# Softmax sums of an attention kernel: replicated over partitions by a DMA through DRAM instead of by GpSimd and TensorE

**Profile.** One profiled execution on the slowest core, in us unless ns is written; L12 is line 12 of the kernel. 1 busy time (PEld: TensorE's weight loads), 2 busy tenths in 40 slices (PEclk: granted clock), 3 DMA queues, 4 the chain that ended last, 5 costly groups with the idle time before them and its releaser, 6 DMA issues.

```text
span 591.9 us, 17197 instructions
## 1 busy us (share of the span) xinstructions
PE 563.3 (95%) x5128; PEld 510.7 (86%) x5128; DVE 520.5 (88%) x1752; ACT 495.8 (84%) x1545; POOL 435.7 (74%) x544
## 2 busy tenths in 40 slices
PE   3778999999999999999999999999999999999985
PEld 3678899999999999999999999999999999998863
DVE  5788999998899999889999989999998999988884
ACT  4368988889898888989889898988889889887882
POOL 4765888787778878777888777788777778875311
PEclk9899999999999999999999999999999999999999
DMA  6057666556766556676655667665566766645660
GB/s 213 0 117 176 144 143 152 145 146 163 178 144 158 139 144 155 158 178 142 163 146 134 160 155 179 144 166 145 134 157 153 179 149 160 148 117 141 150 158 36
DMA packets 52971, 86.85 MB, mean 147 GB/s; under 512 B 10256, under 2 KB 11792, under 8 KB 52880
## 3 DMA queue, kind: packets, MB, share of 16 engines
q1 hardware_dynamic: 52736, 85.50, 58.7%
q10 hardware_dynamic: 144, 0.26, 0.1%
HBM read 10.23 MB, written 8.39 MB: 31 GB/s over the span
## 4 chain that ended last, share of the span: by engine, by line
PE 90%; DVE 4%; ACT 3%; issue 2%; DMA 1%; POOL 1%; DVEq 0%; ACTq 0%; POOLq 0%
PE d_ps L776 45%; PE pt_ps L842 18%; PE s_ps L830 12%; PE o_ps L866 10%; PE d_ps L851 2%; PE d_ps L802 2%; ACT probs L685 2%; DMA xt<-in_x_dram 1%; ACT h L642 0%; DVE s_ps L513 0%; DVE qk_s L464 0%; DVE h1t_s L450 0%; DVE attn L535 0%; POOL rs L306 0%; DVE st L470 0%
## 5 line engine op out<-in xcount | busy, mean ns | idle before, releaser
L685 ACT ACTIVATE probs<-s_ps,nmax 128x256 f32<-128x256 f32 x512 | 238.3, 474 | 44.0 <-DVE nmax L513 42.5
L513 DVE CUSTOM_DVE_ANT_0 s_ps<-s_ps,far 128x256 f32<-128x256 f32 x512 | 206.2, 447 | 33.8 <-PE s_ps L830 33.0
L842 PE MATMUL pt_ps<-ident,probs 128*128 128x128 f32 x1024 | 154.0, 273 | 6.9 <-ACT probs L685 5.0
L842 PEld LDWEIGHTS pt_ps<-ident,probs 128*128 128x128 f32 x1024 | 117.4, 140 | 10.6 <-ACT probs L685 9.7
L830 PE MATMUL s_ps<-qk_st 128*128 128x256 f32 x512 | 113.0, 302 | 0.4 <-ACT probs L685 0.4
L685 ACT ACTIVATION_READ_ACCUMULATOR probs<-s_ps,nmax 128x1 f32 x512 | 103.8, 203 | 0.0
L830 PEld LDWEIGHTS s_ps<-qk_st 128*128 128x128 f32 x512 | 78.2, 190 | 25.4 <-issue 24.9
L296 POOL TENSOR_TENSOR qk_s<-qk_f,qk_s 128x512 fp32r<-128x512 f32 x60 | 77.1, 1284 | 26.9 <-DVE qk_s L458 26.9
L522 DVE COPY probs_t<-pt_ps 128x512 f32<-128x512 f32 x128 | 85.5, 668 | 3.7 <-PE pt_ps L842 3.7
L695 ACT ACTIVATE probs_t<-pt_ps 128x512 f32<-128x512 f32 x128 | 77.5, 605 | 5.4 <-PE pt_ps L842 5.2
L513 DVE DVE_READ_ACCUMULATOR2_ANT nmax<- 128x1 f32 x512 | 70.9, 139 | 0.0
(11 more groups left out here) (76 smaller groups left out, 1049.2 us busy)
## 6 DMA issues: line engine op xcount, KB each, us to landing
qk_st<-qk_s SPq DMA_DIRECT2D x512, 128.0 KB, 2.4
xt<-in_x_dram SPq DMA_DIRECT2D x32, 256.0 KB, 3.3
out_dram<-x SPq DMA_DIRECT2D x32, 256.0 KB, 2.6
adj_nat<-in_adj_dram ACTq DMA_DIRECT2D x1, 256.0 KB, 3.8
w_in<-in_L_gnn_weight_dram SPq DMA_DIRECT2D x1, 256.0 KB, 3.9
w_in<-in_L_gnn_Wq_dram SPq DMA_DIRECT2D x1, 256.0 KB, 5.7
w_in<-in_L_gnn_Wk_dram SPq DMA_DIRECT2D x1, 256.0 KB, 6.7
w_in<-in_L_gnn_Wv_dram SPq DMA_DIRECT2D x1, 256.0 KB, 6.3
```

Source lines behind the costliest of these rows:

```text
L513: last = nc.vector.tensor_tensor_reduce(bank[:, c, :], bank[:, c, :], far[:, c, :], 1.0, BIG, ALU.add, ALU.min, nmax[:, b.slot(2), h, c:c ...
L685: last = nc.scalar.activation(probs[:, h % 4, c, :], s_ps[h % S_BANKS][:, c, :], ACT.Exp, bias=nmax[:, b.slot(2), h, c:c + 1], scale=-1.0, ...
L842: last = nc.tensor.transpose(pt_ps[h % 2][:, d, P * c:P * (c + 1)], probs[:, h % 4, c, P * d:P * (d + 1)], ident[:, :])
```

**Timings so far.**

- median of 3 runs: 593.5 us (593.28 to 596.29)
- profiled execution: its time, its span: 594.53 us, 591.9 us
- TensorE matmuls, share of the span busy: 95%
- VectorE, ScalarE, GpSimd: 88%, 84%, 74%
- granted TensorE clock: 0.997
- DMA, mean rate: 147 GB/s

**Reference program.**

```python
h = relu(layernorm(x));  x = x + (adj @ h) @ W0 + b0
h = relu(layernorm(x))
q, k, v = h @ Wq + bq, h @ Wk + bk, h @ Wv + bv          # 8 heads of 32
s = q @ k.T / sqrt(32) + (1 - adj) * -1e9                # per head
out = softmax(s) @ v                                      # per head, then joined
x = x + out @ Wo + bo
```

**Modification.** The reciprocals are written into the first 16 columns of a 128x128 `zinv` (in the order quad member, group, chunk), transposed once, and moved by ScalarE to `zrow` (16 x 128). One DMA writes `zrow` to a DRAM scratch `zd`, a second reads it back into `zt`, each row broadcast to 32 partitions. SyncE issues both between the first four and the last twelve stack DMAs of the next batch; the stack of a batch moves to the following step's code. The transposition of the sums moves from head 2 to head 0. The banks of `transpose_h1` and `aggregate` are exchanged, with the waits that belong to them.

```diff
-        zinv = sb("zinv", [P, C, H])
-        zrep = sb("zrep", [P, C, H, HD])
+        zinv = sb("zinv", [P, P])
+        zrow = sb("zrow", [H * C, P])
+        zd = nc.dram_tensor("zd", [2, J, G * C * P], f32, kind="Internal").ap()
...
+            def sums_out(b):
+                wait(sp, zrow_ready, b.count(1, 1))
+                wait(sp, zt_in, b.count(16, -16))
+                sp.dma_start(zd[b.slot(2), :, :].rearrange("j (e p) -> (j e) p", p=P),
+                             zrow[:, :]).then_inc(zd_out, 16)
+            def sums_back(b):
+                wait(sp, zd_out, b.count(16, 16))
+                wait(sp, attn_f, b.count(1, 0))
+                sp.dma_start(zt[:, :, :].rearrange("p g n -> p (g n)"),
+                             zd[b.slot(2), :, :].unsqueeze(1).broadcast_to([J, HD, G * C * P])).then_inc(zt_in, 16)
...
             def step(b, n):                       # SyncE
+                if has(n, 1):
+                    stack(b.plus(1), range(0, 1))
+                if has(n, -1):
+                    sums_out(b.plus(-1))
                 if has(n, -2):
                     store(b.plus(-2))
+                if has(n, -1):
+                    sums_back(b.plus(-1))
+                if has(n, 1):
+                    stack(b.plus(1), range(1, J))
                 if has(n, 5):
...
                     load_x(nxt)
-                if has(n, 2):
-                    stack(b.plus(2))
...
-            def replicate_sums(b):                # GpSimd, first in its step
-                wait(pool, zinv_ready, b.count(1, 1))
-                wait(pool, zt_mm, b.count(1, 0))
-                nc.gpsimd.tensor_tensor(
-                    zrep[:, :, :, :].rearrange("p c h d -> p (c h) d"),
-                    zinv[:, :, :].rearrange("p c h -> p (c h)").unsqueeze(2).broadcast_to([P, C * H, HD]),
-                    ones[:, :].unsqueeze(1).broadcast_to([P, C * H, HD]), ALU.mult).then_inc(zrep_ready, 1)
...
             def normalise(b):
-                wait(dve, zt_ready, b.count(1, 1))
+                wait(dve, zt_in, b.count(16, 16))
...
-            def move_yt(b, bank=1):
+            def move_yt(b, bank=0):
-            def move_h1t(b, bank=0):
+            def move_h1t(b, bank=1):
+            def move_sums(b):
+                wait(act, zt_mm, b.count(1, 1))
+                wait(act, zd_out, b.count(16, 0))
+                nc.scalar.activation(zrow[:, :], d_ps[0][0:H * C, 0, 0:P], ACT.Copy).then_inc(zrow_ready, 1)
...
                         move_probs(b, 0)          # ScalarE, h == 0
+                    if h == 0 and has(n, -1):
+                        move_sums(b.plus(-1))
...
-                    if h == 3 and has(n, -1):
-                        move(b.plus(-1), zt[:, :, :], d_ps[0], zt_mm, attn_f, zt_ready)
...
-            def aggregate(b, bank=1):
+            def aggregate(b, bank=0):
-            def transpose_h1(b, bank=0):
+            def transpose_h1(b, bank=1):
...
             def transpose_sums(b):
-                wait(pe, zrep_ready, b.count(1, 1))
-                for g in range(G):
-                    for c in range(C):
-                        last = nc.tensor.transpose(
-                            d_ps[0][:, g, P * c:P * (c + 1)],
-                            zrep[:, c, HG * g:HG * (g + 1), :].rearrange("p h d -> p (h d)"), ident[:, :])
-                last.then_inc(zt_mm, 1)
+                wait(pe, zinv_ready, b.count(1, 1))
+                nc.tensor.transpose(d_ps[0][:, 0, 0:P], zinv[:, :], ident[:, :]).then_inc(zt_mm, 1)
...
+                    if h == 0 and has(n, -1):     # TensorE
+                        if has(n, 1):
+                            wait(pe, v_ready, b.count(1, 2))
+                        else:
+                            wait(pe, zrow_ready, b.count(1, -1))
+                        transpose_sums(b.plus(-1))
                     if h == 0 and has(n, 2):
-                        wait(pe, v_ready, b.count(1, 2))
-                        transpose_h1(b.plus(2))
-                    if h == 1 and has(n, 3):
                         if has(n, -2):
                             wait(pe, x2_ready, b.count(1, -1))
                         else:
                             wait(pe, qk_full[1], b.count(1, 2))
+                        transpose_h1(b.plus(2))
+                    if h == 1 and has(n, 3):
+                        if has(n, -1):
+                            wait(pe, zrow_ready, b.count(1, 0))
+                        else:
+                            wait(pe, v_ready, b.count(1, 2))
                         aggregate(b.plus(3))
...
                     if h == 2 and has(n, -1):
-                        transpose_sums(b.plus(-1))
                         weighted(b.plus(-1), 1)
...
                     if h == 4 and has(n, 3):
-                        if has(n, -1):
-                            wait(pe, zt_ready, b.count(1, 0))
-                        else:
-                            wait(pe, h1t_f, b.count(1, 3))
+                        wait(pe, yt_f, b.count(1, 4))
                         graph_product(b.plus(3))
```

More of the change, by code:

```diff
@@ L90, in gnn_attention_kernel @@
         eps = sb("eps", [P, C])
-        ones = sb("ones", [P, 1])
         adj_nat = sb("adj_nat", [P, C, N])
@@ L180, in gnn_attention_kernel @@
         pt_out = [sem("pt_out0"), sem("pt_out1")]
-        pv_mm, zinv_ready, zrep_ready, zt_mm, zt_ready = map(
-            sem, ("pv_mm", "zinv_ready", "zrep_ready", "zt_mm", "zt_ready"))
+        pv_mm, zinv_ready, zt_mm, zrow_ready, zd_out, zt_in = map(
+            sem, ("pv_mm", "zinv_ready", "zt_mm", "zrow_ready", "zd_out", "zt_in"))
         attn_f, attn_hi, attn_lo = sem("attn_f"), sem("attn_hi"), sem("attn_lo")
@@ L236, in store, with stack @@
                 sp.dma_start(rows(out[b.index(), :, :]), x2[:, b.slot(2), :, :]).then_inc(stored[b.slot(2)], 16)
-            def stack(b):
+            def sums_out(b):
[8 more added lines that the diff above has]
+                             zd[b.slot(2), :, :].unsqueeze(1).broadcast_to([J, HD, G * C * P])).then_inc(zt_in, 16)
+            def stack(b, quads=range(J)):
                 p = b.slot(2)
                 wait(sp, qk_lo[1], b.count(1, 1))
-                for j in range(J):
+                for j in quads:
                     for r in range(4):
@@ L258, in fill @@
                 load_x(Batch(4))
-                for u in range(2):
-                    stack(Batch(u))
+                stack(Batch(0))
             def step(b, n):
+                if has(n, 1):
+                    stack(b.plus(1), range(0, 1))
+                if has(n, -1):
+                    sums_out(b.plus(-1))
                 if has(n, -2):
                     store(b.plus(-2))
+                if has(n, -1):
+                    sums_back(b.plus(-1))
+                if has(n, 1):
+                    stack(b.plus(1), range(1, J))
                 if has(n, 5):
@@ L290, in _ @@
             nc.gpsimd.memset(eps[:, :], EPS)
-            nc.gpsimd.memset(ones[:, :], 1.0).then_inc(ident_ready, 1)
+            nc.gpsimd.memset(zinv[:, :], 1.0).then_inc(ident_ready, 1)
             pool.wait_ge(ident_ready, 2)
@@ L378, in step @@
             def step(b, n):
-                if has(n, -1):
-                    replicate_sums(b.plus(-1))
                 if has(n, 2):
@@ L525, in invert_sums @@
                 wait(dve, exp_ready, b.count(H, H))
-                wait(dve, zrep_ready, b.count(1, 0))
-                nc.vector.reciprocal(zinv[:, :, :],
-                                     zsum[:, b.slot(2), :, :].rearrange("p h c -> p c h")).then_inc(zinv_ready, 1)
+                wait(dve, zt_mm, b.count(1, 0))
+                nc.vector.reciprocal(
+                    zinv[:, 0:H * C].rearrange("p (j g c) -> p j g c", g=G, c=C),
+                    zsum[:, b.slot(2), :, :].rearrange("p (g j) c -> p j g c", g=G)).then_inc(zinv_ready, 1)
             def normalise(b):
-                wait(dve, zt_ready, b.count(1, 1))
+                wait(dve, zt_in, b.count(16, 16))
                 wait(dve, pv_mm, b.count(G, G))
@@ L939, in step @@
                             wait(pe, qk_full[1], b.count(1, 2))
+                        transpose_h1(b.plus(2))
[4 more added lines that the diff above has]
+                            wait(pe, v_ready, b.count(1, 2))
                         aggregate(b.plus(3))
                     if h == 2 and has(n, -1):
-                        if has(n, 2):
-                            wait(pe, h1t_f, b.count(1, 3))
-                        elif has(n, 1):
-                            wait(pe, v_ready, b.count(1, 2))
-                        else:
-                            wait(pe, zt_ready, b.count(1, -1))
-                        transpose_sums(b.plus(-1))
                         weighted(b.plus(-1), 1)
                     if h == 3 and has(n, 2):
[L953 to L956, removed]
+                        wait(pe, h1t_f, b.count(1, 3))
```

(5 more changed lines are left out.)

**After the run.** Slower: a run takes 27.4% more time than it did.

The changed kernel takes 756.67 us (median of 4 runs, 752.65 to 759.95) beside 593.39 us before: a ratio of 1.274, 95% interval 1.265 to 1.283. It is slower by 163 us. The profiled execution took 759.71 us, its span is 757.8 us.

A forecast was written before the change was run, and what follows sets the result against it. The prediction took TensorE, busy for 95% of the span, to bound the kernel. From 593.5 us it took 10 off for TensorE's work, added 10 for its new wait, 1 for late sums and 3 at the end: 597.5 us, range 587 to 607.

The forecast's parts named there:

- The broadcast, the size of an x load, 3.3 us: Sums' way back into zt: lands 3.3 us after the sums reach DRAM, at about 311.4, so 0.7 us late.
- VectorE's idle times take up most: VectorE's idle times before the minima, 0.32 us on average, absorb most of the 0.7 us delay; 1 us allowed in all.
- TensorE's gain of 0.32 us a step: Fewer transpositions save TensorE 10 us over 31 steps, but h1's transposition waits 0.33 us or more for x2: about 0.
- The rival way: VectorE runs ahead through GpSimd's 1.04 us shorter stream and a faster h1t cast; x2 wait halved, about 590 us.
- 3 us more at the end: After the last reciprocal nothing hides the sums' round trip: 6.9 us to the normalisation in place of 3.7, 3 us more.

**Why the prediction was wrong.**

The forecast was 597.5 us (587 to 607); the kernel took 756.7. The direction came out, at a chance of 0.47 for slower, but the term behind it was far too small: the forecast allowed 1 us for sums that come late in the steps and 3 us for them at the end, and they cost nearly all of the 163 us.

**The main cause** is the shape of the DMA that broadcasts the sums. Its source is 4 rows x 32 copies x 512 numbers, and with 4 as its outer dimension it ran on 4 of the 16 DMA engines: at the end of the trace, with nothing else moving, the DMA share was 0.25 at 98 GB/s, where a store of the same 256 KB had 0.71 at 262 GB/s. The load of `zt` therefore took 7.6 us in a steady step (4.9 us alone, at the end), VectorE stood 4.9 us a batch before the normalisation, 157.1 us in all, and TensorE stood behind it because the next product writes the bank that the normalisation still has to read. With the broadcast sent as four DMAs of 32 partitions each, same bytes and same place in the queue, the kernel took 628.0 us. With 128 different pieces of data in place of the broadcast, in the same 4 x 32 shape, it stayed at 759.4 us (one run). With the wait alone taken away (each batch normalised with the sums of the one before) it took 603.1 us.

The Trainium skill, "DMA: Bandwidth & Descriptors", section "Why a DMA increments its semaphore by 16 and not by 1", states the rule: a DMA uses the largest number of engines up to 16 that divides the slowest dimension of both of its sides, and of a DMA that SyncE issues only the engines used report completion. The traces agree with it in three ways: the share of 0.25 above; the packets of 2 KB at the end of the trace, four at a time in the broadcast and 16 in the store; and the count of the smallest packets (under 512 B), 10256 before, 10896 after and 12816 with four DMAs. That is 20 more per batch (640 / 32), 16 + 4 for the two new DMAs, and 80 more (2560 / 32), 16 + 4 x 16, with the split, if each of these packets is one engine's report, as the 16 of 4 bytes behind the store and the 4 behind the broadcast at the end of the trace suggest.

Step by step:

- **"The broadcast, the size of an x load, 3.3 us": the step that failed.** The size of a DMA was taken as its price. An x load has 128 rows as its outer dimension; the broadcast has 4. It measured 7.6 us. The rest of that sum held: the sums were predicted to be back in DRAM and the broadcast issued about 5.2 us after the stack DMAs begin, and in five successive steps it was 4.6 to 6.0.
- **"VectorE's idle times take up most" of a delay of 0.7 us: this failed too.** Nothing of it was taken up. With four DMAs, 16 of 26 steady steps had VectorE wait for the sums, 0.29 to 1.58 us, and these steps were longer than 17.37 us by their wait and another 0.10 to 0.22 us; the other ten took 17.36 to 17.59 us, and the mean of all 26 was 18.1. In one step the sums took 4.2 us to come back, VectorE waited 0.77 us, and the step took 18.29 us. In it the two casts of q and k on VectorE took 1.01 and 1.02 us, where they took 0.70 and 0.58 us with the wait taken away; each ended 0.28 to 0.29 us after the end of a GpSimd instruction that ran beside it. TensorE waited 0.74 us for x2, the sum of the residual and the output product, in place of 0.20. The slower casts lie on the way to x2 and would explain what came on top of the wait; no run shows that by itself. With the way back issued 1.6 us earlier in the step, the four DMAs gave 607.4 us and steps of 17.36 us.
- **TensorE's gain of 0.32 us a step (three transpositions fewer) spent by a new wait for x2, since the transposition of h1 now uses the bank that x2 is read from: right in kind, a little short.** The wait was forecast as 0.33 us. With the wait for the sums taken away, where this shows undisturbed, TensorE's weight load waited 0.44 us a step for x2 and the step was 17.36 us against 17.23. The rival way, VectorE running ahead so that the wait is halved, did not come about, although the cast of h1, 1.19 us before, was down to 0.43 us. The bank exchange was not undone by itself, so this rests on the trace alone.
- **3 us more at the end, where nothing hides the round trip: right in kind, too small.** It was 7.6 us. From the last reciprocal (739.63) to the last normalisation (749.67) it was 10.0 us, where 6.9 was forecast and 3.7 had been: 3.8 until the sums go out (743.40), since their transposition stood behind an output product on TensorE, 1.4 until the way back is issued, and 4.9 for the slow broadcast. The last output product is another 1.3: 2.90 us in place of 1.61, at a granted clock of 0.50 (1.2 GHz) after TensorE had stood for 7.6 us.

**What to carry to other kernels.**

Before a DMA is priced by its bytes, look at the outermost dimension of both its sides: here 4 in place of 32 made 256 KB land in 7.6 us in place of 4.2, and that is 129 us of 757. A broadcast with its copies as an inner dimension is where this hides; one DMA per source row avoided it here. And a DMA put into a chain between engines cost its whole lateness in every step here, since a bank and an in-order stream hung on its reader; issued ahead of bulk transfers that had slack, it cost 20.6 us less (628.0 to 607.4).

**What the runs showed of the hardware that was not expected.**

- A DMA on few engines took longer with full ones behind it on the same queue: the 4-engine broadcast took 4.9 and 5.1 us in the last two batches, which have no stack DMAs after it, and 6.3 to 9.4 us in the others, with twelve. The other transfers took longer too: the median landing of an x load was 5.2 us after the change, 3.3 us before and 2.9 us with the four DMAs.
- VectorE's float32 to fp32r cast of 128 x 512 (fp32r is the type of the kernel's split operands) does not run beside every GpSimd instruction. Two rows of VectorE and two of GpSimd, in the kernel with four DMAs (timeline):

```profile
309.44 1.28 POOL L316 TENSOR_TENSOR attn_s<-attn,attn_s 128x512 fp32r<-128x512 f32 x1 [1.68 <-DVE attn_s L453]
310.00 1.01 DVE L467 CAST qk_s<-qk_f 128x512 fp32r<-128x512 f32 x1
...
314.73 1.29 POOL L316 TENSOR_TENSOR h_s<-h,h_s 128x512 fp32r<-128x512 f32 x1
315.28 1.02 DVE L467 CAST qk_s<-qk_f 128x512 fp32r<-128x512 f32 x1
```

The GpSimd instructions end at 310.72 and 316.02, the casts at 311.01 and 316.30, 0.28 to 0.29 us later both times; with GpSimd idle the same kind of cast takes 0.42 us. In the kernel before, the cast of h1 of 1.19 us ended in the same way, 0.28 us after a GpSimd instruction (305.44 and 305.16). The Trainium skill, "SBUF — State Buffer", section "Who interferes with whom", has such a cast and GpSimd compete for one pair of ports, which the one that starts first holds until it ends. These four rows agree: the cast that is issued second ends a fixed time after GpSimd does.
